# Attention over 48x48 tokens: folded maxima transposed ahead of the next block's first scores, one maximum fewer to fold, and the first output tiles computed inside the attention stage

**Profiler page.** The page is one execution under the profiler, slowest core; times in us unless marked ns, Lnnn a source line. Parts: engine busy times, 40 slices in busy tenths (PEclk is TensorE's granted clock), DMA queues, the critical chain, the costliest instruction groups (busy, mean ns, idle before and its releaser), DMA issues. The chain is left out here.

```text
span 4217.8 us, 88347 instructions
## 1 busy us (share of the span) xinstructions
PE 4099.4 (97%) x30024; PEld 1901.6 (45%) x30024; DVE 3278.0 (78%) x4032; ACT 2763.7 (66%) x3557; POOL 1773.6 (42%) x572
## 2 busy tenths in 40 slices
PE   7999999999999999998999989999999999999989
PEld 4554344444444444444555544444444444444445
DVE  3111999999999999997322239999999999999962
ACT  1112888888888888886000018888888888888840
POOL 0000455555555555553100005555555555555520
PEclk9999999999999999999999999999999999999999
DMA  4112000101000000011333220101000000000116
GB/s 176 75 75 94 10 27 19 37 13 32 20 28 22 22 23 26 26 49 51 118 102 127 97 95 9 31 20 32 19 28 24 22 22 26 24 21 30 42 47 215
DMA packets 157932, 208.41 MB, mean 49 GB/s; under 512 B 9008, under 2 KB 144304, under 8 KB 156848
## 3 DMA queue, kind: packets, MB, share of 16 engines
q1 hardware_dynamic: 137712, 179.28, 12.9%
q10 hardware_dynamic: 20160, 28.32, 1.8%
HBM read 113.19 MB, written 94.37 MB: 49 GB/s over the span
## 5 line engine op out<-in xcount | busy, mean ns | idle before, releaser
L589 POOL TENSOR_TENSOR prob<-prob,mx 128x1056 f32<-128x1056 f32 x564 | 1752.6, 3107 | 2237.0 <-DVE prob L589 2237.0
L753 ACT ACTIVATE prob<-psum_att 128x768 f32<-128x768 f32 x1728 | 1353.9, 822 | 938.6 <-PE psum_att L684 535.4
L684 PE MATMUL psum_att<-qst,kst 64*128 64x384 f32 x6912 | 1286.2, 504 | 30.3 <-DMA kst<-qk_scratch 17.8
L769 ACT ACTIVATE prob<-prob 128x1152 f32<-128x1152 f32 x1152 | 1292.9, 1175 | 16.5 <-POOL prob L589 14.5
L695 PE MATMUL psum_att<-prob,vst 128*32 128x384 f32 x13824 | 1239.3, 490 | 0.4 <-issue 0.4
L856 DVE TENSOR_TENSOR run<-psum_att,run 128x768 f32<-128x768 f32 x1152 | 1057.8, 947 | 24.3 <-PE psum_att L684 23.1
L589 DVE TENSOR_TENSOR prob<-prob,mx 128x1248 f32<-128x1248 f32 (+1 forms) x576 | 972.1, 1688 | 0.0
L684 PEld LDWEIGHTS psum_att<-qst,kst 64*128 64x128 f32 x6912 | 621.9, 187 | 575.2 <-issue 174.2
L695 PEld LDWEIGHTS psum_att<-prob,vst 128*32 128x32 f32 x13824 | 393.7, 109 | 718.4 <-issue 529.1
L870 DVE TENSOR_TENSOR two_tiles<-prob 128x768 f32<-128x768 f32 x564 | 534.4, 948 | 0.0
L309 PE MATMUL psum<-xc_l,wq 128*128 128x384 f32 x1536 | 504.0, 489 | 9.9 <-DVE qk_l L406 4.8
(11 more groups left out here) (56 smaller groups left out, 1690.9 us busy)
## 6 DMA issues: line engine op xcount, KB each, us to landing
qk_scratch<-qk_l SPq DMA_DIRECT2D x48, 768.0 KB, 3.5
v_scratch<-vo_l SPq DMA_DIRECT2D x24, 768.0 KB, 3.5
qst<-qk_scratch SPq DMA_DIRECT2D x96, 192.0 KB, 2.4
kst<-qk_scratch SPq DMA_DIRECT2D x96, 192.0 KB, 2.4
vst<-v_scratch SPq DMA_DIRECT2D x96, 192.0 KB, 2.5
att_scratch<-ob ACTq DMA_DIRECT2D x96, 192.0 KB, 1.9
attc_l<-att_scratch SPq DMA_DIRECT2D x24, 768.0 KB, 5.4
x_sb<-in_x SPq DMA_DIRECT2D x8, 1152.0 KB, 14.0
```

What stands on the lines that cost most here:

```text
L589: return engine.tensor_tensor(x, x, m, ALU.subtract)
L684: mm = nc.tensor.matmul(psum[:, 2 * k + e, 0:CH], kst[rows, (3 * c + k) * P:(3 * c + k + 1) * P], qst[par][rows, :], start=True, stop=True ...
L753: nc.scalar.activation(prob[par][:, :, s, :], s_banks(k)[:, :, 0:CH], ACT.Copy).then_inc(copied, 1)
L769: nc.scalar.activation(x, x, ACT.Exp, scale=SCALE).then_inc(exp_done, 1)
```

**Timings so far.**

| | before |
|---|---|
| median of 3 runs | 4220.55 us (4219.03 to 4221.05) |
| the profiled execution | 4219.53 us |
| its span in the trace | 4217.8 us |
| TensorE busy | 4099.4 us, 97% |
| VectorE busy | 3278.0 us, 78% |
| ScalarE busy | 2763.7 us, 66% |
| GpSimd busy | 1773.6 us, 42% |
| TensorE busy from 1000 to 1400 us | 396.15 of 400 us |
| VectorE busy from 1000 to 1400 us | 393.00 of 400 us |

**Reference program.**

```
# layer 0
xn  = group_norm(x, 32 groups) * gn_w + gn_b
q,k,v = split(qkv_w @ xn + qkv_b)
a   = softmax(q^T (k / sqrt(64))) applied to v
x   = proj_w @ a + proj_b + x
# layer 1
e   = 32 channels that depend on the row h, and 32 that depend on the column w
q   = [x, e] @ Wq ;  k = [x, e] @ Wk ;  v = x @ Wv
o   = softmax(q k^T / sqrt(64)) v
out = (o @ Wout + bout) + x
```

**Patch.**

- The running maxima are kept in two tiles instead of three. The copies of slots 0 and 1 are joined at the start of group 1, each later slot goes to the tile of its parity, and one operation folds the two tiles at the end of the block instead of two operations. The number of VectorE operations stays the same.
- `turn` is issued ahead of the first group's scores of the next block, not behind them. `reduce` now also waits for the scores that go to the same pair of banks.
- The share of the shift that VectorE takes is 208 of 384 columns for each group, but 304 for group 3.
- The denominators' transposes use other banks, and their reductions and `norm` other slots.
- The first chunk's four output tiles are computed by TensorE inside the attention stage's last three blocks of work, two at (48, c = 2 and 3) and two at (50, c = 2 and 3). The stage behind starts with its second chunk.
- The table of the position embedding is no longer built. The row part is added as the scores' q and k tiles leave PSUM, the column part by a second addition in SBUF.
- The image and the q/k weights are loaded in halves, each with its own semaphore.

```diff
@@ -26,10 +26,12 @@
 NORM_STEPS = 10
-SHIFT_DVE = 208
+XH = 2
+SHIFT_DVE = [208, 208, 208, 304, 208, 208]
 SHIFT_LAG, EXP_LAG, PAIR_LAG, PV_LAG = 8, 9, 11, 11
 TURN_AT, BROADCAST_AT = 0, 1
 PV_COPY_AT, DEN_TURN_AT, DEN_SPREAD_AT, STORE_AT = 4, 3, 4, 4
+OUT_AHEAD = {(0, 2): (0,), (0, 3): (1,), (2, 2): (2,), (2, 3): (3,)}
 
...
@@ -138,8 +140,9 @@
                 b, c = divmod(n, CT)
-                sp.dma_start(gn["x"][:, c, b * HW:(b + 1) * HW],
-                             x_d[c * P:(c + 1) * P, b * HW:(b + 1) * HW]).then_inc(gn["x_in"][n], 16)
+                for h in range(XH):
+                    tokens = slice(b * HW + h * HW // XH, b * HW + (h + 1) * HW // XH)
+                    sp.dma_start(gn["x"][:, c, tokens], x_d[c * P:(c + 1) * P, tokens]).then_inc(gn["x_in"][n][h], 16)
 
...
@@ -284,6 +291,9 @@
 
+            if out_proj:
+                pe.wait_ge(w_in[out_proj["w_at"]], 16)
+                pe.sem_inc(out_mm, CT)
             if emb:
...
@@ -291,20 +301,17 @@
                 mm.then_inc(emb_mm, 1)
-            if out_proj:
-                pe.wait_ge(w_in[out_proj["w_at"]], 16)
-                out_tiles(0, 0)
-            pe.wait_ge(w_in[qkv["w_at"]], 16)
-
             def pair(it, last):
                 for p in range(2):
                     i = 2 * it + p
                     pe.wait_ge(xc_ready, CT * (i + 1))
                     for m in range(MT):
+                        if is_block(i, 0) and m % CT == 0:
+                            pe.wait_ge(w_in[qkv["w_at"][m // CT]], 16)
                         if m >= 4:
-                            pe.wait_ge(qk_out, MT * i + m - 3)
+                            pe.wait_ge(qk_read, MT * i + m - 3)
                         elif m == 0 and not is_block(i, 0):
-                            pe.wait_ge(qk_out, MT * i)
+                            pe.wait_ge(qk_read, MT * i)
                         for c in range(CT):
...
@@ -373,8 +373,12 @@
                     if out_proj:
-                        dve.wait_ge(out_mm, CT * i + c + 1)
-                        d = nc.vector.scalar_tensor_tensor(out=xc[p][:, c, :], in0=out_bank(c),
+                        if is_block(i, 0):
+                            dve.wait_ge(out_proj["early"]["out_mm"], c + 1)
+                        else:
+                            dve.wait_ge(out_mm, CT * i + c + 1)
+                        d = nc.vector.scalar_tensor_tensor(out=xc[p][:, c, :],
+                                                           in0=psum[:, c, 0:CH] if is_block(i, 0) else out_bank(c),
                                                            scalar=out_proj["bias"][:, c:c + 1], in1=res[p][:, c, :],
...
@@ -398,13 +403,15 @@
                         if emb:
-                            if is_block(i, 0):
-                                dve.wait_ge((emb_dve, emb_pool)[m % 2], m // 2 + 1)
-                            elif mt == 0:
+                            if mt == 0 and not is_block(i, 0):
                                 dve.wait_ge((q_stored, k_stored)[half], 16 * i)
                             dve.wait_ge(qk_mm, MT * i + m + 1)
-                            nc.vector.tensor_tensor(qk[half][:, mt, :], qk_bank(m), emb_of(i, m), ALU.add)\
-                                .then_inc(qk_out, 1)
+                            nc.vector.tensor_tensor(image(qk[half][:, mt, :]), image(qk_bank(m)), emb_rows(i, m),
+                                                    ALU.add).then_inc(qk_read, 1)
+                            if m > 0:
+                                add_cols(i, m - 1)
+                            if m == MT - 1:
+                                add_cols(i, m)
                         if norm and is_block(i, 1):
...
@@ -481,6 +485,10 @@
                     i = 2 * it + p
+                    if is_block(i, 0):
+                        pe.wait_ge(early["out_mm"], CT)
+                        pe.sem_inc(out_mm, CT)
+                        continue
                     pe.wait_ge(att_in[p], 16 * (it + 1))
...
@@ -647,7 +663,7 @@
             def turn(t):
-                pe.wait_ge(folded, 2 * (t + 1))
+                pe.wait_ge(folded, t + 1)
                 for e in range(2):
...
@@ -665,13 +681,13 @@
                 for r in range(3):
-                    mm = nc.tensor.transpose(psum[:, 3 + r, CH:512], den[:, r * P:(r + 1) * P], ident)
+                    mm = nc.tensor.transpose(turned_den(t)[:, r, :], den[:, r * P:(r + 1) * P], ident)
                 mm.then_inc(den_turned, 1)
 
             def spread_den(t):
                 pe.wait_ge(widened, t + 1)
                 for r in range(3):
-                    mm = nc.tensor.transpose(psum[:, 2 * r, CH:512], dwide[:, r, :], ident)
+                    mm = nc.tensor.transpose(spread_part(t, r), dwide[:, r, :], ident)
                 mm.then_inc(spread, 1)
...
@@ -713,27 +729,38 @@
 
+            def first_out_tiles(tiles):
+                pe.wait_ge(ahead["w_in"], 16)
+                pe.wait_ge(ahead["att_in"], 16)
+                for m in tiles:
+                    w = [ahead["w"][:, c, m * P:(m + 1) * P] for c in range(CT)]
+                    out_projection(nc, psum[:, m, 0:CH], w, ahead["att"]).then_inc(ahead["out_mm"], 1)
+
             def body(t, par):
                 for c in range(KC):
                     spare_free(t, c)
+                    if c == TURN_AT and not before(t, 1) and live(t - 1):
+                        bank_free(t, c, 2)
+                        turn(t - 1)
                     if c == BROADCAST_AT and not before(t, 1) and live(t - 1):
                         broadcast_max(t - 1, c)
                     if c == DEN_TURN_AT and not before(t, 3) and live(t - 3):
-                        bank_free(t, c, 2)
+                        bank_free(t, c, 1)
                         turn_den(t - 3)
                     if c == DEN_SPREAD_AT and not before(t, 3) and live(t - 3):
-                        bank_free(t, c, 2)
+                        bank_free(t, c, 1)
                         spread_den(t - 3)
                     if live(t):
                         for k in range(3):
                             bank_free(t, c, k)
                             scores(t, par, c, k)
-                    if c == TURN_AT and not before(t, 1) and live(t - 1):
-                        bank_free(t, c, 2)
-                        turn(t - 1)
                     tv, pv, cv = behind(t, par, c, PV_LAG)
                     if live(tv):
                         weigh(tv, pv, cv)
+                    if not live(t) and (t - NB, c) in OUT_AHEAD:
+                        bank_free(t, c, 2)
+                        first_out_tiles(OUT_AHEAD[t - NB, c])
+                    if live(tv):
                         add_keys(tv, pv, cv)
...
@@ -827,7 +854,7 @@
                     pool.wait_ge(dve_shifted, group(t, c))
-                    shift_part(nc.gpsimd, par, c, SHIFT_DVE, CH).then_inc(pool_shifted, 1)
+                    shift_part(nc.gpsimd, par, c, SHIFT_DVE[c], CH).then_inc(pool_shifted, 1)
 
...
@@ -838,30 +865,35 @@
                 dve.wait_ge(turned, t + 1)
+                if live(t + 1):
+                    dve.wait_ge(scored, scored_count(slot(t + 1, 3 * TURN_AT + r)))
                 if not before(t, 1):
                     dve.wait_ge(broadcast, t)
                 nc.vector.tensor_reduce(mcol[:, :, r], s_banks(r)[:, :, CH:512], AX.X, ALU.max).then_inc(reduced, 1)
 
             def maximum(t, par, s):
-                r = run[s % 3]
+                r = run[s % 2]
                 dve.wait_ge(scored, scored_count(slot(t, s)))
-                if s < 6:
-                    dve.wait_ge(copied, slot(t, s - 3))
-                    if not before(t, 1):
-                        dve.wait_ge(folded, 2 * t)
-                    other = prob[par][:, :, s - 3, :]
+                if s == 3:
+                    dve.wait_ge(copied, slot(t, 2))
+                    other = prob[par][:, :, 2, :]
                 else:
-                    dve.wait_ge(maxed, maxed_count(t, s - 3))
+                    dve.wait_ge(maxed, maxed_count(t, s - 2))
                     other = r[:, :, :]
                 nc.vector.tensor_tensor(r[:, :, :], s_banks(s % 3)[:, :, 0:CH], other, ALU.max).then_inc(maxed, 1)
+
+            def join_copies(t, par):
+                dve.wait_ge(copied, slot(t, 1))
+                if not before(t, 1):
+                    dve.wait_ge(folded, t)
+                nc.vector.tensor_tensor(run[0][:, :, :], prob[par][:, :, 0, :], prob[par][:, :, 1, :], ALU.max)\
+                    .then_inc(maxed, 1)
 
             def fold_slots(t):
                 dve.wait_ge(maxed, maxed_count(t, KT - 1))
                 if not before(t, 1):
                     dve.wait_ge(turned, t)
                 nc.vector.tensor_tensor(fold[:, :, :], run[0][:, :, :], run[1][:, :, :], ALU.max).then_inc(folded, 1)
-                dve.wait_ge(folded, 2 * t + 1)
```

(90 more changed lines are left out.)

**Estimate beforehand.** TensorE and VectorE together were taken to bound steady attention. Some 90 blocks at 0.15 us (13 us), two ends (10 us), start (1.5 us) and table (1 us) gave 25 us less: 4196 us, range 4176 to 4213 us.

**Outcome.** The edit cost 1.4% of the run time.

| | before | after |
|---|---|---|
| median | 4220.8 us (4219.03 to 4221.24) | 4278.92 us (4278.44 to 4281.17) |
| span of the profiled execution | 4217.8 us | 4276.9 us |

The ratio is 1.014 with a 95% interval of 1.0122 to 1.0157: the change makes the kernel slower by 58 us.

What follows compares the result with a forecast made beforehand.

Steps and rivals of the forecast that it cites:

- TensorE and VectorE bound the block together: Steady attention: both engines limit a 32.25 us block; TensorE's idle 0.3 us is all a block can give.
- The smaller GpSimd part of group 3 saves VectorE's stalled shift, 1.3 us for 0.6 us of more work: Shift after group 3's: GpSimd's 80 columns, about 1.4 us, end near VectorE's start; saves 1.3 us, costs 0.6 us.
- VectorE therefore gets 0.7 us ahead: Steady block: the saved stall puts VectorE 0.7 us ahead when TensorE needs the fold.
- The fold is late by about 0.2 us: Block boundary: a single fold would be 0.5 us late, but with VectorE ahead only about 0.2 us.
- the rival in the prediction: Block boundary: VectorE doesn't get ahead and the fold stays 0.5 us late per block; slower by over 0.2%: chance 0.06.
- The order is nearly free once VectorE is ahead: Next block's start: TensorE needs the fold done first, about 0.2 us late; blocks still fall 0.15 us to 32.10 us.
- Ten us from the two ends of attention, 1.5 us from the start, 1 us from the embedding table: Outside steady blocks: output tiles fill waits, 5 us per end; loading in halves 1.5 us; no table 1 us.
- The prediction's strongest way to the other side: All blocks: fold 0.5 us late, 94 times, 47 us less 12 us from the ends: 4255 us; chance of slower 0.06.

**Why the prediction was wrong.**

The forecast was 4196 us, 25 us less than before, and the kernel took 4278.92 us, 58 us more.

**The main cause.** The change puts an operation onto VectorE, in place of one of two folds, that joins the score copies of the first two slots. Both its inputs are in SBUF, and it starts in each block 0.7 us after GpSimd has begun its 3.09 us share of a shift. It stands until that ends and takes 3.19 us instead of 0.95 us, 2.24 us too long in each of the steady blocks. VectorE had almost no slack in attention (393.00 of 400 us busy before, 399.15 after). Its busy time in a block rose from 31.7 to 33.0 us, as the join's stall and 0.6 us for a larger share of one shift outweigh the 1.3 us saved on a shift that had been stalled, and the block grew from 32.26 to 33.07 us. From the first to the last fold the two attention stages took 72.9 us longer. With GpSimd's share at that point cut from 176 to 16 columns and the join left where it is, the join took 1.14 us and the kernel 4205.49 us, though VectorE had 1.0 us more to do per block. With the join put behind the three maxima that follow it, it took 0.95 us, and the kernel 4234.79 us.

**The second cause.** That is still above the time before, not 25 us below it. The transposes ahead of the scores cost 52.6 us in that kernel: with them behind the scores as well it took 4182.22 us, ratio to before 0.991. While the join stalled, this cause didn't show at all.

**Step by step.**

- *TensorE and VectorE bound the block together.* Right. It is why a stall on VectorE came through to the end, and the bound on what a steady block can give held: with join and transposes both moved the block was 31.99 us, 0.27 us less, where TensorE's idle time before was put at 0.3 us.
- *The smaller GpSimd part of group 3 saves VectorE's stalled shift, 1.3 us for 0.6 us of more work.* Right for the shift: 2.72 us became 1.46 us. GpSimd's part took 1.85 us and not 1.4 us, but VectorE came to its shift 0.6 us later too, so only 0.15 us of them overlapped. With the shares made even again the kernel took 4334.33 us, 55.4 us more than the change.
- *VectorE therefore gets 0.7 us ahead.* This is the step that failed. The prediction had read the collision off the trace, for the shift, and didn't ask which other VectorE operation with both inputs in SBUF would meet GpSimd's next shift. Its sum has no term for the new join, as if it cost just what the fold did that it replaces. GpSimd's next shift starts as soon as the freed shift of VectorE has ended, and the join stood where only maxima with one input in PSUM had stood before. It was 2.24 us too long, so VectorE lost more than the 0.7 us it had gained.
- *The fold is late by about 0.2 us.* Missed in size, and 0.2 us doesn't follow from the prediction's own numbers: a fold 0.5 us late on an engine 0.7 us ahead would be in time. TensorE waited 0.62 us in each block, 62.1 us in all. That is the figure of the rival in the prediction (0.5 us), but its reasoning doesn't explain the time: with the transposes put back behind the scores and all else kept, this wait fell to 1.3 us and the kernel still took 4279.45 us. As long as the join stalled, TensorE's wait was VectorE's lateness, shown at the first place where TensorE needs VectorE; with that wait gone, 51.5 us showed ahead of the scores, where it had been 11.4 us.
- *The order is nearly free once VectorE is ahead.* Wrong as well, hidden behind the join. With the join behind the maxima, the transposes ahead of the scores gave 4234.79 us, and behind them 4182.22 us. With them ahead, TensorE holds back all that is queued behind the transposes until the fold is done, the scores of the next two groups too. VectorE then idles 1.60 us ahead of group 1's first maximum (1.01 us with the transposes behind) and works without a gap until the next fold, so each engine waits once for the other in every block. With the transposes behind the scores, TensorE does 2.1 us of work, the first scores, in the time in which the fold ends, and its wait for the fold is 1.3 us in all. With the join left early and GpSimd's part cut, VectorE doesn't idle there and the kernel took 4205.49 us; what the order costs in that form was not measured.
- *Ten us from the two ends of attention, 1.5 us from the start, 1 us from the embedding table.* The sum was near: 13.9 us from the two ends with the table, none from the start. The split wasn't. The middle of the program gave 12.5 us. TensorE's waits in it fell from 26.6 to 16.0 us: 4.8 us for the first sum with the table and 7.0 us at the end of attention went, where the tiles moved ahead now stand, and 1.7 us for a load of weights came. The table's additions had been slow beside GpSimd's (three of 2304 columns took 15.0 us of VectorE's time, and the one that started just before GpSimd's first took 2.56 us); no run takes the table and the tiles apart. The end gave 1.4 us: TensorE's waits there fell only from 11.5 to 9.9 us, as the last stage now waited 9.3 us for its second chunk's load. At the start TensorE began at 24.26 us instead of 25.48 us, and by the first fold that was gone (427.0 against 426.9 us).

The prediction's strongest way to the other side named 4255 us. It had the direction and a late fold, but not the cause.

**What to carry to other kernels.**

Before an operation with both inputs in SBUF goes onto a full VectorE, look at what GpSimd is doing at that point of the timeline: price it by the time until GpSimd is done, not by its elements. If it collides, move it by a few operations, put an operation with a PSUM input in its place, or give the two engines other shares there. And a wait on the bottleneck's neighbour says where lateness shows, not where it comes from: only taking the wait away (here: no gain at all) tells the two apart, and it can be worth a lot (here 52.6 us) once the real cause is gone.

**What the runs showed of the hardware.**

- A stalled VectorE operation is recorded as busy and not as waiting: the join's 3.19 us show no idle time, and VectorE's busy share rose. The sign of a collision is a duration well over that of its own kind, 3095 ns against 947 ns.
- The other way round, GpSimd seems to stand behind VectorE. Its shift took 3.12 us for 1056 elements, 1.85 us for 480 and 1.04 us for 96; the differences are 2.1 to 2.2 ns an element, which leaves 0.8 us in each. In the timelines each of them started 0.1 to 0.2 us after a VectorE sum of 0.95 us with both inputs in SBUF, so the 0.8 us could be the rest of that sum. No run took that sum away, and this stays open.
- TensorE's busy time grew from 4099.4 to 4126.5 us with the same 30024 matmuls. Scores whose bank came free late are recorded as 2.85 us for twelve matmuls instead of 2.21 us, so a wait in the middle of such a group seems to be counted as busy too.
